# Shared expert's first groups moved among the last attention steps, and the attention preparation alternated group by group

## The chip, the cores and the metric

One core of a Trainium2 chip runs the kernel. The metric is the device time of one execution in microseconds. The engines are named as in the profile: PE (TensorE, matmuls), PEld (its weight loads), DVE (VectorE), ACT (ScalarE), POOL (GpSimd), SP (DMA queues). They run at the same time, each takes its instructions in order, and they wait for each other by semaphores.

## The reference, cut to what matters

A macaron block on x of 2048 tokens x 128: half an FFN, attention, half an FFN, each behind a layer norm.

```python
x = x + 0.5 * ffn(layernorm(x))
x = x + attn(layernorm(x))
x = x + 0.5 * ffn(layernorm(x))
# ffn: a shared expert and 8 routed ones, inner width 256, each token weighs its two best
shared = (silu(x @ sg.T) * (x @ su.T)) @ sd.T
probs = sigmoid(x @ router.T + bias); scores, idx = top_k(probs, 2); scores /= scores.sum()
out = shared + sum_e w[:, e] * ((silu(x @ gate[e]) * (x @ up[e])) @ down[e])
# attn: 4 heads of 32, 64 slots; q, k with rope; sk, sv = clip(x @ w1 @ w2 + b)
logits = (tril(q k^T) @ exp(sk)) * scale / cumsum(exp(sk));  p = softmax(logits)
o = tril((p / cumsum(exp(sv))) @ exp(sv)^T) @ v
out = (rmsnorm_per_head(o) * gnorm * silu(x @ Wg)) @ Wo
```

## The kernel before

The tokens are 16 chunks of 128 (`NC`), in four groups of four chunks (`NG`, `GT`). The FFN works on one expert and one group at a time, in two halves of the inner width. For every half unit PE makes the gate and the up projection (`unit`, L1156 to L1165, three matmuls of 128x512 each, since the float32 values are split in a high and a low float16 part), ACT takes silu of the gate (`gate_s`, L321), DVE multiplies (`hidden`, L808), ACT rounds to `h_hi` (L326), DVE makes the rest `h_lo` (`rest_of`, L814), PE projects down in two halves of twelve narrow matmuls (`down_half`, L1151), and DVE adds them to the residual, weighted per token (`add_half`, L797). The shared expert is expert 0 and needs no routing weights. On PE the order within a step is unit half 0, a down half of an older group, unit half 1, another down half. A unit waits until the product of two half units before is done (`hmul_done`), a down half until `h_lo` of its group is done and the down tile has been added.

Ahead of each stage x is normed, group by group: `moments` on DVE (L706, L710), `root` on POOL (L532, L534), `centre` on DVE (shift and the last chunks of `xn`, L717, L723), `apply` on ACT (the other chunks of `xn`, L298), `turn` on PE (four transposes, L1118), `high` on ACT (L310) and `low_part` on DVE (L730), which split the turned group into two float16 parts. For the FFN the router's small matmuls follow (`router`, L1121), then `route_z`, the sigmoid (`scores` on ACT, with a table load on either side, L331), and eight routing steps on DVE (`route_best` L749, `route_which` L755, down to `route_weights` L789), laid between the halves of the shared expert. The second FFN begins on PE only when the last residual of attention is added (`y_added`, L1170).

The preparation of attention (`prepare`) projects a turned group to the low rank, value and gate tiles on PE, copies them on ACT (L359, L362, L365) and makes `low_st` on DVE (L870). PE turns groups 0 to 2 first, each behind six idle matmuls (`keep_busy`, L1205, on zeros), then prepares group 0, turns group 3, and prepares the others. `low_ps`, `v_ps` and `g_ps` have two banks of PSUM each. POOL multiplies the gates by the norm weights (L673) and goes on to the first rotation of attention.

Attention is a pipeline over the chunks: in step i the chunks i, i-1, i-2 and i-3 are at stages front, mid, last and end (`stages`, `attention`). `attn_step` of each engine fixes the order by hand. The last three steps (16, 17, 18) only drain the pipeline. In them PE has idle matmuls by the table `BUSY`, DVE makes the moments of groups 0 to 2 in step 17 (`early_moments`), and hooks (`before`) place the first norm steps of the second FFN. Behind attention PE turns the four groups, with eight or four idle matmuls between, and runs the router, then `ffn(1)`.

## Time and profile before

| | us |
|---|---|
| median of three runs | 505.26 (504.86 to 506.14) |
| the profiled execution | 506.52 |
| its span, first to last instruction | 504.6 |
| PE busy | 457.1 (91%) |
| DVE busy | 429.7 (85%) |
| ACT busy | 297.4 (59%) |
| POOL busy | 136.9 (27%) |
| mean granted PE clock | 0.985 |

Times of the trace are microseconds from the start of the span; a duration in a timeline is that of the instruction or of the merged group. Brackets at the end of a line give the idle time of the engine just before it and what ended that. The granted clock is the share of full speed (1.00 is 2.4 GHz, 0.50 is 1.2 GHz). Matmuls overlap, so the distance of their starts says more than their own duration; on DVE and ACT too the next instruction begins some 0.1 us before the end of the one before.

### The profile page before, as it was taken

How to read it: one execution, taken by the hardware profiler on the slowest of the kernel's cores; microseconds unless marked ns; L12 is line 12 of the kernel's file. 1: busy time of each engine (PE TensorE's matmuls, PEld its weight loads, DVE VectorE, ACT ScalarE, POOL GpSimd, SP SyncE). 2: the span in 40 equal slices, each digit the busy share in tenths (PEclk: the TensorE clock that was granted, in tenths of full speed). 3: DMA queues.
4: the chain of work that ended last, by engine and by line, in shares of the span. 5: the costliest groups of instructions: out<-in, count | busy, mean ns of one | idle time of the engine just before them, and what ended most of it. 6: DMA issues, size and time to landing. Idle time of an engine off the chain costs nothing.

```text
span 504.6 us, 12378 instructions
## 1 busy us (share of the span) xinstructions
PE 457.1 (91%) x3989; PEld 320.9 (64%) x3989; DVE 429.7 (85%) x1173; ACT 297.4 (59%) x626; POOL 136.9 (27%) x183
## 2 busy tenths in 40 slices
PE   1789999999999798999999999959799999999996
PEld 0445555666666576779888898836356666666664
DVE  3589999999999963799999999754899999999996
ACT  3645555555556486687877878514555555555553
POOL 2206499900000244354645445341000000000000
PEclk9999999999999989999999999987999999999999
DMA  6101320000000000000000000000000000000002
GB/s 214 32 1 33 106 69 2 1 0 0 0 0 2 1 1 1 1 2 1 0 0 0 0 0 0 2 0 1 2 0 2 0 0 0 0 0 0 0 0 83
DMA packets 6701, 7.04 MB, mean 14 GB/s; under 512 B 818, under 2 KB 5170, under 8 KB 6676
## 3 DMA queue, kind: packets, MB, share of 16 engines
q1 hardware_dynamic: 6532, 6.33, 4.1%
q10 hardware_dynamic: 144, 0.39, 0.2%
q8 instruction: 14, 0.23, 0.2%
q14 instruction: 11, 0.09, 0.1%
HBM read 5.67 MB, written 1.05 MB: 13 GB/s over the span
## 4 chain that ended last, share of the span: by engine, by line
PE 69%; DVE 14%; ACT 7%; issue 6%; POOL 2%; DMA 1%; DVEq 0%; ACTq 0%; POOLq 0%
PE bank L1151 14%; PE bank L1165 9%; PE bank L1163 9%; PE bank L1164 9%; DVE h L808 5%; ACT gate_s L321 3%; PE bank L1205 3%; DVE h_lo L814 3%; PE bank L1344 3%; PE bank L1307 3%; PE bank L1356 2%; DVE x L797 2%; PE bank L1265 1%; PE bank L1313 1%; PE bank L1319 1%
## 5 line engine op out<-in xcount | busy, mean ns | idle before, releaser
L326 ACT ACTIVATE h_hi<-h 128x512 f16<-128x512 f32 x144 | 90.7, 630 | 131.2 <-DVE h L808 131.2
L808 DVE SCALAR_TENSOR_TENSOR h<-bank,gate_s 128x512 f32<-128x512 f32 x144 | 99.4, 690 | 26.2 <-ACT gate_s L321 18.7
L1151 PE MATMUL bank<-w_hi,h_hi 128*128 (+1 forms) x576 | 105.1, 220 | 14.1 <-DVE h_lo L814 9.4
L1163 PE MATMUL bank<-xt_hi,w_hi 128*128 128x512 f16 x288 | 110.3, 383 | 1.2 <-DVE h L808 1.2
L1164 PE MATMUL bank<-xt_hi,w_lo 128*128 128x512 f16 x288 | 110.2, 383 | 0.0
L1165 PE MATMUL bank<-xt_lo,w_hi 128*128 128x512 f16 x288 | 110.2, 383 | 0.0
L1151 PE MATMUL bank<-w_hi,h_lo 128*128 (+1 forms) x576 | 104.7, 219 | 0.0
L1151 PE MATMUL bank<-w_lo,h_hi 128*128 (+1 forms) x576 | 104.7, 219 | 0.0
L814 DVE TENSOR_TENSOR h_lo<-h,h_hi 128x512 f16<-128x512 f32 x144 | 102.2, 710 | 0.1
L797 DVE SCALAR_TENSOR_TENSOR x<-bank,wts,x 128x128 f32<-128x128 f32 x288 | 86.4, 342 | 1.0 <-PE bank L1151 0.9
L321 ACT ACTIVATE gate_s<-bank 128x512 f32<-128x512 f32 x144 | 83.5, 580 | 0.0
L1151 PEld LDWEIGHTS bank<-w_hi,h_hi 128*128 128x128 f16 x576 | 56.3, 98 | 39.2 <-DVE h_lo L814 18.3
L1151 PEld LDWEIGHTS bank<-w_lo,h_hi 128*128 128x128 f16 x576 | 56.4, 98 | 12.0
L1151 PEld LDWEIGHTS bank<-w_hi,h_lo 128*128 128x128 f16 x576 | 56.5, 98 | 0.0
L1165 PEld LDWEIGHTS bank<-xt_lo,w_hi 128*128 (+1 forms) x288 | 28.4, 99 | 34.7 <-issue 1.3
L1163 PEld LDWEIGHTS bank<-xt_hi,w_hi 128*128 (+1 forms) x288 | 28.4, 99 | 20.5 <-DVE h L808 2.1
L1164 PEld LDWEIGHTS bank<-xt_hi,w_lo 128*128 (+1 forms) x288 | 28.4, 99 | 18.1 <-issue 1.1
L635 POOL TENSOR_TENSOR state<-state_raw,blocks 128x384 f32<-128x384 f32 x15 | 15.4, 1030 | 45.1 <-PE bank L1356 45.1
L1205 PE MATMUL bank<-zero 128*128 128x384 f16 x126 | 27.5, 356 | 0.0
L532 POOL TENSOR_SCALAR var_e<-mv 128x4 f32<-128x4 f32 x12 | 3.4, 280 | 86.3 <-issue 68.2
L389 ACT ACTIVATE qk_t<-bank 96x1024 f16<-96x1024 f16 x16 | 16.3, 1019 | 12.4 <-PE bank L1265 12.4
L552 POOL TENSOR_SCALAR wsc<-wf 128x768 f32<-128x768 f32 x6 | 14.1, 2355 | 33.7 <-DVE wts L789 26.8
(164 smaller groups left out, 814.1 us busy)
## 6 DMA issues: line engine op xcount, KB each, us to landing
wf<-in_w_ffn SPq DMA_DIRECT2D x8, 384.0 KB, 3.3
x<-in_x SPq DMA_DIRECT2D x4, 256.0 KB, 4.6
out_dram<-x SPq DMA_DIRECT2D x4, 256.0 KB, 2.3
cst<-in_consts SPq DMA_DIRECT2D x1, 455.0 KB, 5.0
wf<-in_w_ffn ACTq DMA_DIRECT2D x1, 384.0 KB, 3.8
wqkvg<-in_w_qkvg SPq DMA_DIRECT2D x1, 256.0 KB
wslots<-in_w_slots SPq DMA_DIRECT2D x3, 64.0 KB
wo<-in_w_out SPq DMA_DIRECT2D x1, 64.0 KB
```

The costliest lines, as they stand in the source:

```text
L321: act.activation(gate_s[:, ih, :], gate_ps[ih][:, :], ACT.Silu, scale=1.0 / (XS * WS)).then_inc(silu_done, 1)
L326: act.activation(h_hi[:, g, ih, :], h32[:, ih, :], ACT.Copy).then_inc(hhi_done, 1)
L389: act.activation(qk_t[0:STACK, p, :, :], qk_t_ps[0:STACK, :].rearrange("p (a t) -> p a t", a=2 * H), ACT.Copy).then_inc(S["qk_t_copied"], 1)
L635: nc.gpsimd.tensor_tensor(state[:, p, :], state_raw[:, :], blocks[:, :], ALU.mult).then_inc(S["state_copied"], 1)
L797: i = nc.vector.scalar_tensor_tensor(x[:, t, :], down_ps[j][:, c % 2 * P:(c % 2 + 1) * P], wts[:, t, e:e + 1] if isinstance(e, int) else w ...
L808: nc.vector.scalar_tensor_tensor(h32[:, ih, :], up_ps[ih][:, :], HS / (XS * WS), gate_s[:, ih, :], ALU.mult, ALU.mult).then_inc(hmul_done, 1)
L814: nc.vector.tensor_tensor(h_lo[:, g, ih, :], h32[:, ih, :], h_hi[:, g, ih, :], ALU.subtract).then_inc(hlo_done, 1)
L1151: i = mm(dst, hp[:, g, ih, c * P:(c + 1) * P], wcols(wp, e, at, D), start=(k == 0), stop=(k == 3 * IH - 1))
L1163: mm(ps[:, :], wcols(w_hi, e, at, P), xt_hi[:, ts], start=True, stop=False)
L1164: mm(ps[:, :], wcols(w_lo, e, at, P), xt_hi[:, ts], start=False, stop=False)
L1165: mm(ps[:, :], wcols(w_hi, e, at, P), xt_lo[:, ts], start=False, stop=True).then_inc(done, 1)
L1205: mm(ps[:, 0:HM + 4 * DK], zero16[:, 0:P], zero16[:, :], start=True, stop=True)
```

## The change

In the seam behind attention the last two steps are no longer run by `attn_step`: `attention` ends with step 16, and each engine has the remaining links of chunks 14 and 15 written out, with the norm of the four groups and eight half units of the shared expert (all four groups) among them. The start of a half unit waits for its group alone (`xt_lo_done`). The eight differences `h_lo` of these units, and the two last routing steps, are POOL's; `route_best` and `route_which` come before the loop over experts, the other routing steps lie within the first two steps of expert 1. The idle matmuls of this seam and its early moments are gone; moments of group 0 come ahead of step 16. The turned groups now share one bank (bank 6), the router's results of the second FFN have bank 7, and ACT loads the Silu table behind step 16, then Sigmoid for the scores, then Silu again.

In the seam ahead of attention group 0 is turned within `ffn(0)`, ahead of the last two down halves; then PE alternates: turn 1, prepare 0, turn 2, prepare 1, turn 3, prepare 2, prepare 3. `low_ps` has bank 0, `v_ps` banks 1 and 2, `g_ps` bank 3. Seven idle matmuls remain there of 22.

```diff
-        xt_ps = [bank[6:8], bank[6:8], bank[2:4]]
+        xt_ps = [bank[6:8], bank[6:8], [bank[6], bank[6]]]
+        router_ps = [bank[5][:, 0:NC * ER], bank[7][:, 0:NC * ER]]
-        low_ps, v_ps, g_ps = [b[0:6 * LOW, :] for b in bank[0:2]], bank[2:4], bank[4:6]
+        low_ps, v_ps, g_ps = [bank[0][0:6 * LOW, :]] * 2, bank[1:3], [bank[3]] * 2
...
             apply(1, 0)
+            high(1, 0)
             apply(1, 1)
-            high(1, 0)
+            high(1, 1)
+            prepare(0)
             apply(1, 2)
-            high(1, 1)
+            high(1, 2)
+            prepare(1)
             apply(1, 3)
-            high(1, 2)
-            prepare(0)
             high(1, 3)
-            for g in range(1, NG):
-                prepare(g)
+            prepare(2)
+            prepare(3)
...
-            attention(act, attn_step, before)
+            attention(act, attn_step)
+            act.preload_act_table(ACT.Silu)
+            apply(2, 0)
+            copy_o(*out14)
+            high(2, 0)
+            o_square(*fifteen)
             apply(2, 1)
+            half(1, 0, 0, True, 0)
+            copy_o(*out15)
+            high(2, 1)
+            half(1, 0, 0, True, 1)
             apply(2, 2)
+            half(1, 0, 1, True, 0)
+            high(2, 2)
+            half(1, 0, 1, True, 1)
             apply(2, 3)
+            half(1, 0, 2, True, 0)
+            half(1, 0, 2, True, 1)
             high(2, 3)
+            act.preload_act_table(ACT.Sigmoid)
             scores(1)
+            half(1, 0, 3, True, 0)
+            half(1, 0, 3, True, 1)
             ffn(1)
...
             attention(pool, attn_step, before)
+            root_o(*out14)
+            gate_o(*fifteen)
+            tokens(2, 1, 2)
+            root_o(*out15)
+            tokens(2, 2, 3)
+            rest_of(IH * SPF, 0, 0)
+            tokens(2, 3, NG)
+            for u in range(1, IH * NG):
+                rest_of(IH * SPF + u, u // IH, u % IH)
+            route_weigh(1)
+            route_weights(1)
...
                 if f:
-                    with dve.Fori(1, E) as e:
+                    step(f, 1, 0, 0, (route_sum, route_inverse), False)
+                    step(f, 1, 1, 0, (route_share, route_pick))
+                    routed(f, 8)
+                    for g in range(2, NG):
+                        step(f, 1, g, 0)
+                    with dve.Fori(2, E) as e:
...
             attention(dve, attn_step, before)
+            norm_squares(*out14)
+            prob_total(*fifteen)
+            prob_scale(*fifteen)
+            norm_variance(*out14)
+            prob_invert(*fifteen)
+            centre(2, 0)
+            norm_apply(*out14)
+            mask_a(*fifteen)
+            moments(2, 1)
+            add_y(*out14)
+            low_part(2, 0)
+            norm_shares(*fifteen)
+            centre(2, 1)
+            norm_squares(*out15)
+            norm_variance(*out15)
+            moments(2, 2)
+            norm_apply(*out15)
+            hidden(1, first, 0, False)
+            add_y(*out15)
             moments(2, 3)
+            low_part(2, 1)
             centre(2, 2)
+            hidden(1, first + 1, 1, False)
+            hidden(1, first + 2, 0, False)
+            low_part(2, 2)
+            hidden(1, first + 3, 1, False)
             centre(2, 3)
+            for j in range(2):
+                add_half(1, 0, 0, j)
+                hidden(1, first + 4 + j, j, False)
             low_part(2, 3)
             route_z(1)
+            add_half(1, 0, 1, 0)
+            hidden(1, first + 6, 0, False)
+            route_best(1)
+            add_half(1, 0, 1, 1)
+            hidden(1, first + 7, 1, False)
+            route_which(1)
             ffn(1)
...
             attention(pe, attn_step)
-            keep_busy(vturn_ps, 8)
+            turn_p(*fifteen)
+            weights_a(*fifteen)
             turn(2, 0)
-            keep_busy(vturn_ps, 4)
+            turn_o(*out14)
+            out_proj(*out14)
+            outputs(*fifteen)
             turn(2, 1)
+            unit(1, 0, 0, 0, False)
+            turn_o(*out15)
+            unit(1, 0, 0, 1, False)
+            out_proj(*out15)
+            unit(1, 0, 1, 0, False)
             turn(2, 2)
+            unit(1, 0, 1, 1, False)
+            down_half(1, 0, 0, 0)
+            unit(1, 0, 2, 0, False)
+            down_half(1, 0, 0, 1)
+            unit(1, 0, 2, 1, False)
+            down_half(1, 0, 1, 0)
             turn(2, 3)
+            for g in range(NG):
+                router(1, g)
+            unit(1, 0, 3, 0, False)
+            down_half(1, 0, 1, 1)
+            unit(1, 0, 3, 1, False)
+            down_half(1, 0, 2, 0)
             ffn(1)
```

PE's part ahead of attention, and the idle matmuls:

```diff
             ffn(0)
             pe.wait_ge(ones_set, 2)
-            for g in range(NG - 1):
-                keep_busy(bank[0], 6)
-                turn(1, g)
             keep_busy(bank[0], 4)
+            turn(1, 1)
+            keep_busy(bank[0], 3)
             prepare(0)
+            turn(1, 2)
+            prepare(1)
             turn(1, 3)
-            for g in range(1, NG):
-                prepare(g)
+            prepare(2)
+            prepare(3)
```

## Rows read from the trace of the kernel before

**Rows 1.** The page: granted PE clock in 40 slices, and the chain's shares.

```profile
PEclk9999999999999989999999999987999999999999
...
PE 69%; DVE 14%; ACT 7%; issue 6%; POOL 2%; DMA 1%; DVEq 0%; ACTq 0%; POOLq 0%
```

**Rows 2.** Windows: length, busy us (instructions) of PE, PEld, DVE, ACT, POOL, clock.

```profile
170.00:175.00 5.00, 1.58 (x26) 1.44 (x27) 4.90 (x20) 2.73 (x6) 1.25 (x3) 1.00 0.01 2
175.00:176.00 1.00, 1.00 (x18) 1.00 (x18) 0.97 (x6) 0.00 (x0) 0.47 (x1) 0.90 0.00 0
176.00:179.00 3.00, 3.00 (x17) 2.06 (x15) 2.90 (x18) 1.26 (x3) 1.34 (x2) 0.50 0.00 0
...
336.00:337.00 1.00, 0.00 (x0) 0.00 (x0) 0.46 (x3) 0.26 (x1) 0.84 (x2) 0.61 0.00 0
...
341.00:346.00 5.00, 5.00 (x19) 3.19 (x18) 1.59 (x10) 1.04 (x3) 1.91 (x3) 0.50 0.00 0
346.00:347.00 1.00, 1.00 (x7) 0.65 (x6) 0.96 (x3) 0.98 (x3) 0.00 (x0) 0.77 0.00 0
```

**Rows 3.** Timeline of PE behind attention: start, duration, instruction, idle before.

```profile
340.70 0.48 PE L1366 MATMUL bank<-cst,o 128*128 128x128 f32 x1 [6.31 <-DVE o L1013]
```

**Rows 4.** Timeline of DVE, POOL and ACT behind attention.

```profile
330.67 0.86 DVE L706 BATCH_NORM_STATS2 stats<-x 128x6 f32<-128x128 f32 x4
...
334.38 0.28 DVE L992 TENSOR_TENSOR o<-bank,prob_inv 128x128 f32<-128x128 f32 x1
...
335.48 1.04 POOL L534 TENSOR_TENSOR rstd<-var_e,power 128x4 f32<-128x4 f32 x1
...
352.86 1.28 ACT L331 ACT_TABLE_LOAD   x1
354.16 0.60 ACT L321 ACTIVATE gate_s<-bank 128x512 f32<-128x512 f32 x1
```

**Rows 5.** Timeline of DVE and PE at the start of expert 1.

```profile
372.07 0.61 DVE L797 SCALAR_TENSOR_TENSOR x<-bank,wts,x 128x128 f32<-128x128 f32 x2 [0.39 <-PE bank L1151]
...
374.69 0.38 PE L1163 MATMUL bank<-xt_hi,w_hi 128*128 128x512 f16 x1
375.33 0.38 PE L1163 MATMUL bank<-xt_hi,w_hi 128*128 128x512 f16 x1
...
380.85 0.38 PE L1163 MATMUL bank<-xt_hi,w_hi 128*128 128x512 f16 x1
...
382.81 0.38 PE L1163 MATMUL bank<-xt_hi,w_hi 128*128 128x512 f16 x1
```

**Rows 6.** The chain in order of time: start, us, what.

```profile
359.82 2.18 DVE top_at L755 x18
...
367.28 0.67 PE bank L1151 x12
```

**Rows 7.** Timeline ahead of attention: PE, ACT and POOL.

```profile
174.93 0.22 PE L1151 MATMUL bank<-w_hi,h_hi 128*128 128x128 f16 x1 [3.07 <-DVE x L797]
...
191.41 0.60 ACT L365 ACTIVATE gate_raw<-bank 128x512 f32<-128x512 f32 x1
...
190.09 1.69 POOL L673 TENSOR_TENSOR gates<-gate_raw,gn 128x128 f32<-128x128 f32 x4 [0.29 <-ACT gate_raw L365]
192.08 1.69 POOL L673 TENSOR_TENSOR gates<-gate_raw,gn 128x128 f32<-128x128 f32 x4 [0.29 <-ACT gate_raw L365]
```

**Rows 8.** Groups over the whole run: busy us, mean ns of one, idle before.

```profile
L808 DVE SCALAR_TENSOR_TENSOR h<-bank,gate_s 128x512 f32<-128x512 f32 x144 | 99.4, 690 | 26.2 <-ACT gate_s L321 18.7 <-PE bank L1165 6.5
L326 ACT ACTIVATE h_hi<-h 128x512 f16<-128x512 f32 x144 | 90.7, 630 | 131.2 <-DVE h L808 131.2
L298 ACT ACTIVATE xn<-x,shift,rstd 128x128 f32<-128x128 f32 x32 | 13.6, 483 | 12.9 <-DVE shift L717 12.8
```

**Rows 9.** Groups of DVE from 55 to 95 us, while POOL split weights.

```profile
L814 DVE TENSOR_TENSOR h_lo<-h,h_hi 128x512 f16<-128x512 f32 x19 | 16.0, 843 | 0.0
```

**Rows 10.** Groups of DVE from 105 to 145 us, POOL idle.

```profile
L814 DVE TENSOR_TENSOR h_lo<-h,h_hi 128x512 f16<-128x512 f32 x20 | 13.6, 682 | 0.0
```

More of the change, by code:

```diff
@@ L313, in step, with half @@
             def step(f, e, g, first):
-                s = SPF * f + NG * e + g
                 for ih in range(IH):
+                    half(f, e, g, first, ih)
+            def half(f, e, g, first, ih):
+                    s = SPF * f + NG * e + g
                     u = IH * s + ih
@@ L333, in ffn @@
             def ffn(f):
-                for g in range(NG):
-                    step(f, 0, g, True)
-                    if f == 0 and g == 1:
-                        split_expert(1)
+                if f == 0:
+                    for g in range(NG):
+                        step(f, 0, g, True)
+                        if g == 1:
+                            split_expert(1)
                 if f:
@@ L477, in attn_step @@
                     copy_q(*front)
-            def before(i):
-                if i == NC + 1:
-                    act.preload_act_table(ACT.Sigmoid)
-                if i == NC + 2:
-                    apply(2, 0)
             act.preload_act_table(ACT.Sigmoid)
@@ L662, in attn_step, with before, rest_of, route_weigh @@
                     gate_o(*last)
-            def before(i):
-                if i == NC + 2:
-                    tokens(2, 0, 2)
+            def before():
+                tokens(2, 0, 1)
+            def rest_of(u, g, ih):
+                pool.wait_ge(hhi_done, u + 1)
+                nc.gpsimd.tensor_tensor(h_lo[:, g, ih, :], h32[:, ih, :], h_hi[:, g, ih, :],
+                                        ALU.subtract).then_inc(hlo_done, 1)
+            def route_weigh(f):
+                pool.wait_ge(route_step, 8 * f + 6)
+                for k in range(2):
+                    i = nc.gpsimd.tensor_tensor(pick[:, k, :, :], pick[:, k, :, :],
+                                                share[:, :, k:k + 1].broadcast_to([P, NC, ER]), ALU.mult)
+                i.then_inc(route_step, 1)
+            def route_weights(f):
+                pool.wait_ge(route_step, 8 * f + 7)
+                pool.wait_ge(added, 2 * SPF)
+                nc.gpsimd.tensor_tensor(wts[:, :, 1:E], pick[:, 0, :, :], pick[:, 1, :, :], ALU.add).then_inc(route_step, 1)
             tokens(1, 0, NG)
@@ L1059, in attn_step, with before @@
                     mask_s(*front)
-            def before(i):
-                if i == NC + 2:
-                    centre(2, 0)
-                    centre(2, 1)
+            def before():
+                moments(2, 0)
             moments(0, 0)
@@ L1168, in ffn @@
                 pe.wait_ge(wlo0_done, 1)
[L1169 to L1171 removed]
+                for g in range(NG if f == 0 else 0):
                     unit(f, 0, g, 0, g == 0)
@@ L1478, in attention @@
         step(2 * k + 1, 5)
-    for i in range(NC, NC + 3):
-        if before:
-            before(i)
-        step(i, i)
+    if before:
+        before()
+    step(NC, NC)
 def kernel(**inputs):
```

131 lines of the change are left out of this document (60 added, 71 removed).

## The prediction

> **What bounds the kernel now.** I read the page's chain first: TensorE (PE) holds 69% of it, so inside the experts the kernel is bound by matmuls, and only the seams between stages can give much [rows 1]. Then I looked for the seams where PE is not full. In the loop over experts a half step (six wide matmuls and twelve narrow ones) takes 1.96 us, from 380.85 to 382.81, all of it PE work [rows 5]. The seams are two: 171.7 to 192 us, between the first FFN and attention, and 327 to 371 us, between attention and the second FFN.
>
> In the second seam PE stands for 6.31 us until the last chunk's normed output is there, and its clock goes to half (1.2 GHz) at 336 to 337 us and comes back to 2.4 GHz at 346 to 347 us, after five full microseconds of work [rows 2, 3]. Then the shared expert runs, and the vector engine (DVE) does routing between its halves: 16 maxima 1.18 us in the list, 16 index searches 2.18 us [rows 6]. The routed weights are there only when the addition of 372.07 begins, and the third half of expert 1 starts at 374.69. I use the seventh half of expert 1, at 382.81, as the mark: everything behind it is PE-bound and the same in both kernels [rows 5].
>
> In the first seam PE waits 3.07 us at 174.93, the clock is at half from 176 to 179, and attention can start when GpSimd (POOL) has made the last gates, 1.69 us from 192.08, right behind the activation of 191.41 [rows 2, 7].
>
> **Seam two, part by part.** Removed: three early moments (0.86 us of statistics and their aggregation; together they fill the 3.71 us from 330.67 to 334.38 but for one short addition, so 1.2 each) ahead of the last share of chunk 15 [rows 4]; all idle matmuls there; the wait of the FFN for the last residual. Added: one switch of activation tables (three instead of two), and waits. Moved: eight shared half units (U0 to U7) among the last links of chunks 14 and 15, their differences h_lo to POOL, and the two last routing steps to POOL. I walk the links on the clock of the old trace, because the steps before are the same. The moments of group 0, now on DVE and POOL ahead of attention's own step 16, cost 0.2 us there: most of the 1.2 us falls into waits.
>
> Link 1. Probabilities, transposes, scaling, mask, turn(2,0), outputs: o1 of chunk 15 is ready at 333.4 instead of 334.7 [rows 4]. Link 2. POOL does gate_o first and the root of group 1 after it (0.43 [rows 7], then 1.04 [rows 4] behind a small addition of some 0.3), so DVE, which has centre(2,1) next, stands until 335.3; behind it are queued the squares of chunk 15. Then centre 0.6, apply 2 x 0.48 [rows 4, 8], and turn(2,1): PE has had nothing from 333.0 to 336.5. That is an idle stretch like the 3.07 us of the first seam and half of the 6.31 here, and both were followed by the half clock [rows 2, 3, 7]; so I take the half clock from 336 on. turn(2,1) 1.0, U0 2 x 1.29 = 2.6 (three matmuls 0.64 us at full clock [rows 5], doubled). Link 3. U0's product 0.65, h_hi 0.63 [rows 8], copy_o; the projection of chunk 15 stands on PE behind U1 and runs at 342.45, when I let the clock be back, the old trace needing about five full microseconds [rows 2]. The last residual addition follows, then moments(2,3) 1.2, low_part(2,1) 0.6, centre(2,2) 0.6, product of U1 0.6, h_hi 0.63, apply(2,2) 0.95: turn(2,2) at 348.25. U2 waits for low_part(2,1) until 345.0, and PE is busy 1.3 of 5.4 us: the clock falls a second time. Link 4. turn 1.0, U3 2.6, product of U3 done at 352.7, centre(2,3), apply(2,3), U4 and U5 with the clock back at about 353.4; products of U4 and U5 done at 355.5 and 357.4; high(2,3) and low_part(2,3) 1.3 each with its wait, to 359.35; router 0.4, z 0.3, scores 0.3, table load 1.28 [rows 4], gate of U6 0.6, its product done at 363.0. Link 5 is DVE alone: maxima 1.18, addition 0.55, product 0.6, searches 2.18, and then the first four half rounds of expert 1, 7.2 us (four additions of 0.52, four products and three differences of 0.6, four small routing steps of 0.1 to 0.4), with 0.3 of waits: 375.0. POOL then weighs and adds, three operations of 128x128 at 0.43 each (1.69 for four [rows 7]) with waits, 1.6 us, and DVE stands; addition, product, difference 1.75, narrow matmuls 0.65: the seventh half of expert 1 starts at 379.0, against 382.81 [rows 5]. Gain 3.8 us.
>
> POOL's differences (128x512) are not in the old trace; 4 x 0.43 = 1.7 us is the bound from above, and the product's 0.69 on DVE the one from below [rows 7, 8]. At 1.7 the one that is needed first, of U1, is still done before the matmuls that read it, so they cost nothing; I take 1.3.
>
> For the table loads: the row shows 1.28 us and the next activation 1.30 us after the load began [rows 4]. The Trainium skill (ScalarE: Activation LUTs, What ACT_TABLE_LOAD costs) adds a drain of about 1.38 us to each switch. By that the Sigmoid and the Silu load in link 4 would take some 2.5 us more and the gain of this seam would be 1.3 us; the row shows no such drain, and I take the row.
>
> **Seam one.** The change turns group 0 ahead of the last narrow matmuls, moves PE's preparation of a group in front of the next turn, and leaves g_ps and low_ps one bank each. DVE: the difference of unit 71 goes 1.2 us earlier, which lets nothing run sooner, since the narrow matmuls also wait for the addition. apply(1,1) is ready at 177.3 and turn(1,1) done at 178.0, where the old kernel was at 180.9. But from there one round is serial: projections of a group 1.99 us (the distance of the gates' rows [rows 7]), its gate activation 0.6, only then the next group's apply, 3 x 0.48 less overlap = 1.25, and its turn 0.6, with waits 4.55 us. Two rounds and two projections more bring the last gate activation to 192.35, against 192.0 [rows 7]: 0.35 us lost with a full clock. PE is again without work for 1.8 us until 173.55 and 0.6 after it, so half clock as in the old kernel from about 176 [rows 2]; now the first projections lie in it and behind the idle matmuls that run at half speed: 1.0 more. I take +1.4 us. Ends: -0.3 (a round shorter by the waits I counted) and +4 (the two idle stretches of 1.85 us in front of turn(1,2) and turn(1,3) bring the half clock again and one group's projections take 4.0 instead of 2.0).
>
> **Sum.** 3.8 - 1.4 = 2.4 us less. The profiled execution took 506.52 us with a span of 504.6; it becomes 504.1 with a span of 502.2. The median of the runs is 505.26, so I forecast 502.9 us.
>
> **The rivals.** *The clock stays up* (or returns sooner): seam two then goes link by link without doubled matmuls; U2 starts at 342.8, not 345.0, and the seventh half at 375.5: 7.3 us gained; seam one costs 0.35. Time 505.26 - 7.0 = 498.3. For it: the half units put much more PE work here than the idle matmuls did. Against: 3.5 us without any work, and the rows of both seams.
>
> *The clock falls in the preparation* (slower). Its place are the two idle stretches of 1.85 us in seam one. If both are followed by the half clock, the projections of groups 1 and 2 take 2.0 us more each, seam one costs 5.4, and the first steps of attention, whose idle matmuls are the only cover against it, begin at half clock: 1.5 to 3 us. With the 3.8 of seam two: 508.3. It decides from a loss of 3.8 us in seam one. For it: 3.07 us of waiting were enough at 174.93 [rows 2, 7]. Against: 1.85 is less, with 2.6 us of full work between.
>
> *DVE and POOL get in each other's way.* While POOL split weights, h_lo on DVE took 843 ns in the mean, and 682 later [rows 9, 10]; now POOL works beside DVE in links 3 to 5. With 0.16 us on a dozen operations, and POOL's routing steps at twice 0.43, the DVE-bound link 5 is some 2.2 us longer: 505.1, no change. This is also the case where the change does not do what it says: the shared expert is early, but expert 1 still waits for the weights.
>
> **How the numbers follow.** Forecast 45% (own range 501.0 to 504.2), clock up 20%, DVE and POOL 20%, slower 15%. The range goes from 499.0 to 507.0: below it lies the middle of the first rival, above it that of the slower one. A measurement of this kernel can tell about 0.3% (1.5 us) from no change. Faster by more: 0.39 of the forecast, 0.20, and 0.06 of the third case, 0.65. Within: 0.06 + 0.14 + 0.03 = 0.23. Slower: 0.12.
>
> **What would show it.** Right: the granted clock at half somewhere in 336 to 342 and again in 347 to 353; PE idle about 3.5 us in front of turn(2,1), released by ACT and behind it POOL; the last gate activation of the preparation at 193 to 194; expert 1's seventh half at 380 to 381 (379.0 plus seam one's loss). Wrong: a clock at full in all of 327 to 355 (first rival), the last gate later than 196 or attention starting at half clock (second), h_lo on POOL over 1.7 us and DVE operations next to it lengthened (third). Not covered: a wait between copy_o and the half units that I have read wrongly; each of those is in order on its engine, so an error of one place costs 1 to 2 us.

## The result

| | before | after |
|---|---|---|
| median of 20 runs each, us | 506.0 (504.3 to 506.97) | 503.58 (501.25 to 506.19) |
| ratio after to before, 95% interval | | 0.9957 [0.9945, 0.9968] |
| profiled execution: time, span, us | 506.52, 504.6 | 501.25, 499.4 |
| granted TensorE clock, mean over the span | 0.985 | 0.986 |

The change makes the kernel 0.43% faster (2.2 us of 506 by the ratio; the two medians differ by 2.4). The forecast was 2.4 us, and the time lies inside its range. It is 0.7 us above the forecast 502.9 because that was reckoned from a median of three runs, 505.26, and the median of 20 is 506.0. The profiled execution of after is the fastest of its 20, so its trace shows more gain (5.2 us of span) than the median has. Much of what follows explains that gap: in most executions of after the clock is at half for longer than in the profiled one.

From the page of after: the granted clock in 40 slices of 12.5 us, and the costliest group of units' products. They answer to [rows 1] and [rows 8].

```profile
PEclk9999999999999999999999999987899999999999
...
L849 DVE SCALAR_TENSOR_TENSOR h<-bank,gate_s 128x512 f32<-128x512 f32 x144 | 99.4, 690 | 30.3 <-ACT gate_s L325 22.6
```

In [rows 1] the clock has a dip at the first seam (slice 15) and at the second (slices 27 and 28). Here the first dip is missing, and the second is one slice wider (27 to 29). The rows of the windows name it exactly (length, busy us of PE, PEld, DVE, ACT, POOL, then the clock); they answer to [rows 2].

```profile
334.00:335.00 1.00, 0.00 (x0) 0.00 (x0) 0.00 (x0) 0.00 (x0) 0.92 (x2) 0.55 0.00 0
335.00:340.00 5.00, 3.65 (x11) 1.99 (x12) 2.42 (x14) 1.47 (x3) 2.46 (x4) 0.50 0.00 0
340.00:341.00 1.00, 1.00 (x5) 0.42 (x3) 0.69 (x1) 0.16 (x1) 0.00 (x0) 0.53 0.00 0
341.00:344.00 3.00, 1.18 (x7) 0.50 (x5) 1.71 (x10) 1.61 (x4) 1.24 (x2) 1.00 0.00 0
344.00:345.00 1.00, 0.45 (x2) 0.20 (x3) 1.00 (x5) 0.00 (x0) 0.92 (x2) 0.67 0.00 0
345.00:347.00 2.00, 2.00 (x6) 0.54 (x4) 0.59 (x1) 1.38 (x4) 0.94 (x2) 0.50 0.00 0
347.00:348.00 1.00, 1.00 (x6) 0.89 (x6) 0.47 (x1) 0.50 (x2) 0.48 (x1) 0.62 0.00 0
348.00:358.00 10.00, 8.21 (x110) 5.64 (x108) 5.50 (x15) 7.00 (x12) 4.62 (x4) 1.00 0.01 2
358.00:361.00 3.00, 3.00 (x18) 1.89 (x17) 1.23 (x5) 2.19 (x3) 0.00 (x0) 0.50 0.00 0
```

Three falls to 1.2 GHz: 334 to 341, 344 to 348, and one from 358 on. Summed over windows of 1 us as 2 x (1 - clock), that is 6.8, 3.4 and 3.4 us, 13.7 in all; the kernel before has 10.2 here, from 336 to 347.

The second seam on the clock, PE, DVE, ACT and POOL (start, duration, instruction, idle before). It answers to [rows 3] and [rows 4].

```profile
333.05 0.29 DVE L1038 TENSOR_TENSOR o<-bank,prob_inv 128x128 f32<-128x128 f32 x1
...
333.42 0.45 POOL L663 TENSOR_TENSOR o<-o,gates 128x128 f32<-128x128 f32 x1 [3.39 <-DVE o L1038]
333.83 0.23 POOL L546 TENSOR_SCALAR var_e<-mv 128x4 f32<-128x4 f32 x1
334.15 1.04 POOL L548 TENSOR_TENSOR rstd<-var_e,power 128x4 f32<-128x4 f32 x1
335.22 0.17 DVE L758 SCALAR_TENSOR_TENSOR shift<-mv,rstd 128x4 f32<-128x4 f32 x1 [1.88 <-POOL rstd L548]
...
336.35 1.12 PE L1192 MATMUL bank<-cst,xn 128*128 128x128 f32 x4 [3.34 <-ACT xn L298]
```

The stand of 6.31 us [rows 3] has become one of 3.34 us, ahead of the transposes of group 1. Read back from there: POOL multiplies the output with the gate, then makes the root, DVE stands 1.88 us for it, then come DVE's and ACT's parts of the group, then PE.

The start of expert 1 in after; it answers to [rows 5].

```profile
374.92 0.61 DVE L838 SCALAR_TENSOR_TENSOR x<-bank,wts,x 128x128 f32<-128x128 f32 x2 [1.43 <-POOL wts L697]
...
376.86 0.23 PE L1227 MATMUL bank<-w_hi,h_hi 128*128 x1 [1.20 <-DVE h_lo L855]
...
377.54 0.38 PE L1241 MATMUL bank<-xt_hi,w_hi 128*128 128x512 f16 x1
```

The seventh half starts at 377.54, against 382.81 [rows 5]: 5.27 us earlier. From there to the end of the span both kernels take the same, 121.79 us before and 121.86 after.

### The profile page after: what moved, and what is told of

It reads as the page before. It is cut to its first block and busy times, and to the rows that moved or that the text cites. A ratio compares the mean times of both kernels' runs of the same rounds, so it can differ in the third digit from the quotient of the medians.

```text
span 499.4 us, 12217 instructions
## 1 busy us (share of the span) xinstructions
PE 447.6 (90%) x3920; PEld 314.1 (63%) x3920; DVE 423.4 (85%) x1162; ACT 299.0 (60%) x627; POOL 146.7 (29%) x194
## 5 line engine op out<-in xcount | busy, mean ns | idle before, releaser
L1241 PE MATMUL bank<-xt_hi,w_hi 128*128 128x512 f16 x288 | 111.6, 388 | 2.6 <-DVE xt_lo L771 2.6
L855 DVE TENSOR_TENSOR h_lo<-h,h_hi 128x512 f16<-128x512 f32 x136 | 96.7, 711 | 0.1
L1227 PEld LDWEIGHTS bank<-w_hi,h_hi 128*128 128x128 f16 x576 | 56.3, 98 | 36.0 <-DVE h_lo L855 12.5
L1227 PEld LDWEIGHTS bank<-w_lo,h_hi 128*128 128x128 f16 x576 | 56.5, 98 | 12.5 <-issue 0.3
L1192 PE MATMUL bank<-cst,xn 128*128 128x128 f32 x48 | 10.4, 355 | 20.5 <-ACT xn L298 20.4
```

The lines of the kernel that those rows point to most:

```text
L855: nc.vector.tensor_tensor(h_lo[:, g, ih, :], h32[:, ih, :], h_hi[:, g, ih, :], ALU.subtract).then_inc(hlo_done, 1)
L1227: i = mm(dst, hp[:, g, ih, c * P:(c + 1) * P], wcols(wp, e, at, D), start=(k == 0), stop=(k == 3 * IH - 1))
L1241: mm(ps[:, :], wcols(w_hi, e, at, P), xt_hi[:, ts], start=True, stop=False)
```

## One ruler for all kernels

Executions of the same instructions differ by up to 0.9 us before the first seam begins. So I measure each seam by two rows of its own trace. Seam one goes from the PE row that waits 0.40 us for DVE's last difference but one of the first FFN to the first slot logits of attention. Seam two goes from the last but one output projection to the seventh half of expert 1. PE's timeline of before:

```profile
170.35 0.23 PE L1151 MATMUL bank<-w_hi,h_hi 128*128 128x128 f16 x1 [0.40 <-DVE h_lo L814]
...
192.64 0.38 PE L1252 MATMUL bank<-wslots_st,low_st 98*128 98x512 f16 x1
...
325.25 0.49 PE L1371 MATMUL bank<-wo,o_t 128*128 128x128 f32 x2 [0.37 <-ACT o_t L452]
```

and of after:

```profile
169.85 0.23 PE L1227 MATMUL bank<-w_hi,h_hi 128*128 128x128 f16 x1 [0.40 <-DVE h_lo L855]
...
192.57 0.38 PE L1331 MATMUL bank<-wslots_st,low_st 98*128 98x512 f16 x1
...
325.18 0.49 PE L1450 MATMUL bank<-wo,o_t 128*128 128x128 f32 x2 [0.37 <-ACT o_t L457]
```

Length of each seam in the profiled execution of each kernel, with the us at half clock in it (summed as above), and the median of all its runs:

| kernel | seam one (half clock) | seam two (half clock) | median us | ratio to before |
|---|---|---|---|---|
| before | 22.29 (3.4) | 57.56 (10.2) | 506.0 to 506.3 | 1 |
| after | 22.72 (0) | 52.36 (13.7) | 503.58 | 0.9957 |
| e1 seam two only | 22.27 (3.4) | 53.69 (17.0) | 503.48 | 0.9944 |
| e2 seam one only | 22.73 (0) | 57.51 (10.2) | 507.21 | 1.0008 |
| e3 idle matmuls back | 23.92 (3.4) | 53.54 (10.2) | 501.23 | 0.9888 |
| e4 root ahead of gate | 22.72 (0) | 51.08 (13.7) | 502.77 | 0.9931 |
| e5 routing on VectorE | 23.91 (3.4) | 54.91 (23.9) | 503.12 | 0.9941 |
| e6 seam one kept warm | 22.72 (0) | 55.68 (23.9) | 503.82 | 0.9952 |
| e7 all kept warm | 22.72 (0) | 49.06 (0) | 498.03 | 0.984 |
| e8 seam two alone, warm | 22.28 (3.4) | 49.04 (0) | 497.54 | 0.9829 |
| e9 before kept warm | 21.29 (0) | 54.89 (0) | 502.53 | 0.9927 |
| e10 warm, root behind gate | 22.72 (0) | 50.42 (0) | 499.81 | 0.9872 |
| e11 warm, first seam as before | 21.29 (0) | 48.50 (0) | 496.63 | 0.981 |
| e12 warm, two tiles | 22.32 (0) | 49.05 (0) | 497.65 | 0.983 |

Intervals stand with the experiments. "Warm" says that idle matmuls, matmuls on zeros whose result nobody reads, fill PE's stands so that the clock stays up. The kernels before e7 in the table have other falls of the clock from one execution to the next, so their row is one execution and not the median. The runs of after show it: their mean clock goes from 0.986 (501.25 us) to 0.972 (506.19 us). That is 14 us more at half clock (2 x 0.014 x some 500) for 4.9 us of time, 0.35 us for each us at half clock; a line through all 20 gives 0.27. Their median clock is 0.981, so the execution in the middle has some 5 us more at half clock than the profiled one. The kernels with both seams at a full clock spread by 0.2 to 0.8 us.

## The experiments

### The two seams apart: e1 and e2

The kernel before takes up one seam's edits alone. e1 has all of the change but the preparation of attention; e2 has only that. Of its edit, the tiles and PE's order are shown; the turn of group 0 within `ffn(0)` and the orders of ACT and DVE go with them.

```diff
-        low_ps, v_ps, g_ps = [b[0:6 * LOW, :] for b in bank[0:2]], bank[2:4], bank[4:6]
+        low_ps, v_ps, g_ps = [bank[0][0:6 * LOW, :]] * 2, bank[1:3], [bank[3]] * 2
...
-            for g in range(NG - 1):
-                keep_busy(bank[0], 6)
-                turn(1, g)
-            keep_busy(bank[0], 4)
-            prepare(0)
-            turn(1, 3)
-            for g in range(1, NG):
-                prepare(g)
+            keep_busy(bank[0], 4)
+            turn(1, 1)
+            keep_busy(bank[0], 3)
+            prepare(0)
+            turn(1, 2)
+            prepare(1)
+            turn(1, 3)
+            prepare(2)
+            prepare(3)
```

> The change with its seam between attention and the second FFN alone; the preparation ahead of attention as before. My theory (seam two gives 3.8 us, seam one costs 1.4 with half clock or 0.4 with full): about 3.8 us or 0.75% less than before, ratio 0.9925, which is faster than the whole change (0.9957). Rival (seam one is neutral or a gain, and seam two brings only what the whole change does, 2.2 us): ratio 0.9955 or more.

Measured: 503.48 us, ratio 0.9944 [0.9927, 0.996], 2.8 us less than before. The forecast ratio, 0.9925, lies just outside the interval and the rival's 0.9955 inside it. In the profiled execution (502.81 us) the seam is 57.56 - 53.69 = 3.87 us shorter, with 17.0 us at half clock in it.

> The change with its seam ahead of attention alone. My theory: 0.4 to 1.4 us slower than before, ratio 1.001 to 1.003, the last gate activation 0.3 to 1.5 us later against the end of the first FFN. Rival (alternating the groups helps, as it starts projections 4 us earlier): 0.998 or less.

Measured: 507.21 us, ratio 1.0008 [0.9997, 1.002], 0.4 us more than before, at the lower edge of what was expected. The interval includes 1, so the runs alone show no loss; the traces have the first seam 0.44 us longer (22.73 against 22.29). So the gain is the second seam's alone. In the medians both terms of the sum came out smaller than forecast (3.8 and 1.4), and the net was nearly the same.

### Clock or order in the second seam: e3

The changed kernel with 45 idle matmuls in the second seam:

```diff
             outputs(*fifteen)
+            keep_busy(bank[0], 18)
             turn(2, 1)
...
             out_proj(*out15)
+            keep_busy(bank[0], 12)
             unit(1, 0, 1, 0, False)
+            pe.wait_ge(S["logit_scaled"], NC)
+            keep_busy(bank[4], 7)
             turn(2, 2)
...
-            for g in range(NG):
+            for g in range(NG - 1):
                 router(1, g)
+            pe.wait_ge(hmul_done, IH * SPF + 5)
+            keep_busy(bank[0], 8)
+            router(1, 3)
```

> The whole change, with 45 matmuls on zeros put in PE's waits of seam two: 18 ahead of the turn of group 1, 12 ahead of the third half unit, 7 ahead of the turn of group 2, 8 ahead of the last router matmuls. They compute nothing. My theory (the half clock costs about 3.4 us in this seam): granted clock 1.00 through 327 to 358, and 2.5 to 4 us less than the whole change, ratio to before about 0.989. Rival (the links wait for DVE, ACT and POOL, so PE's clock does not matter): the clock stays up but the time is that of the whole change, 0.9957; or slower, if the idle matmuls stand in front of ready work.

Measured: 501.23 us (499.27 to 504.55), ratio 0.9888 [0.9869, 0.9906], by the ratios 3.5 us less than the changed kernel. Its profiled execution is the slowest of its five (504.55 us, mean clock 0.986); the other four have a mean clock of 0.997 to 1.000 and take 499.27 to 501.28 us. So the slow one isn't typical, but it shows what the idle matmuls leave open. The windows:

```profile
176.00:179.00 3.00, 3.00 (x23) 2.40 (x21) 2.93 (x16) 1.26 (x3) 1.15 (x3) 0.52 0.00 0
...
330.00:339.00 9.00, 8.04 (x34) 6.57 (x34) 4.98 (x21) 3.28 (x7) 1.98 (x5) 0.50 0.00 0
...
340.00:376.00 36.00, 32.46 (x285) 19.63 (x283) 24.43 (x116) 20.04 (x37) 12.81 (x13) 1.00 0.00 1
```

Behind 340 us the clock stays up, so the idle matmuls do what they were put in for. The full clock from 327 us on that was expected isn't there in this execution. It has fallen in the first seam too, from the same instructions that run at a full clock in the traces of after, e2 and e4. Seam one is then 23.92 us long and not 22.72. And in the second seam it fell at 329 us, ahead of all idle matmuls, where the change has taken those of the last attention steps away.

### The root in front of the gate product: e4 and e10

```diff
             root_o(*out14)
-            gate_o(*fifteen)
             tokens(2, 1, 2)
+            gate_o(*fifteen)
```

> The whole change, with one exchange on POOL: the root of group 1 ahead of the gating of chunk 15. My theory (in the trace after the change DVE stands 1.88 us at the centring of group 1, released by this root, and PE 3.34 us behind it): DVE's stand falls to under 0.3 us, the turn of group 1 starts 1.7 us earlier, and 1 to 2 us are gained, 0.992 to 0.994 against before; more if the clock then stays up. Rival (another wait ends just behind it, the normed output of chunk 15 through the projection): the turn is earlier, the end less than 0.5 us.

Measured: 502.77 us, ratio 0.9931 [0.9913, 0.995], 1.3 us less than the changed kernel, as expected, though the two intervals touch. In the timeline of e4 DVE centres right behind its product and stands for nothing:

```profile
335.00 0.29 DVE L1038 TENSOR_TENSOR o<-bank,prob_inv 128x128 f32<-128x128 f32 x1 [0.47 <-PE bank L1435]
335.20 0.15 DVE L758 SCALAR_TENSOR_TENSOR shift<-mv,rstd 128x4 f32<-128x4 f32 x1
```

Whether those 1.3 us are the chain's or the clock's was open, so the step was taken back with the clock held up:

> As the run with both seams kept warm, but with GpSimd's product with the gate ahead of the root of group 1, as in the changed kernel. At a half clock the early root gave 1.3 us. If the root leads the chain to the transposes of group 1 also at a full clock: 1.0 to 1.6 us more than with both seams kept warm, ratio 0.986 to 0.9872. If the stand for the root mattered only because it let the clock fall (rival): within 0.3 us, 0.9834 to 0.9846.

Measured: 499.81 us, ratio 0.9872 [0.9857, 0.9887], by the ratios 1.6 us more than e7 (0.984, below). PE's timeline of e10, then of e7:

```profile
333.69 1.47 PE L1287 MATMUL bank<-zero 128*128 128x384 f16 x8
337.20 0.66 PE L1192 MATMUL bank<-cst,xn 128*128 128x128 f32 x4 [2.05 <-ACT xn L298]
```

```profile
332.95 1.46 PE L1287 MATMUL bank<-zero 128*128 128x384 f16 x8
335.11 0.66 PE L1192 MATMUL bank<-cst,xn 128*128 128x128 f32 x4 [0.69 <-ACT xn L298]
```

The stand differs by 2.05 - 0.69 = 1.36 us, and the length of seam two by the same 1.36 (50.42 against 49.06). The root leads the chain whatever the clock does.

### Routing's last steps: e5

```diff
-            route_weigh(1)
-            route_weights(1)
...
                     step(f, 1, 1, 0, (route_share, route_pick))
+                    route_weigh(f)
+                    route_weights(f)
                     routed(f, 8)
```

The first two lines leave POOL's list, the other two come into DVE's.

> The changed kernel with the last two steps of the second routing (weighing and weights) put back on VectorE, where the kernel before has them; nothing else differs. In the trace of the changed kernel VectorE's first addition of a down half with the weights of the second FFN stands 1.43 us for GpSimd's weights. If that stand reaches the end: the addition no longer waits for GpSimd, VectorE pays the two steps itself (about 0.7 us), and the time falls by 0.3 to 0.7 us against the changed kernel, ratio to the kernel before 0.9943 to 0.9951. If the stand is absorbed by the down halves queued behind it (rival): within 0.3 us of the changed kernel, 0.9951 to 0.9963.

Measured: 503.12 us (500.85 to 506.11), ratio 0.9941 [0.9919, 0.9964]. The interval holds both theories; the clock's spread covers the step. DVE's timeline of e5 shows the price by itself:

```profile
377.90 0.49 DVE L815 TENSOR_TENSOR pick<-cst,top_af 128x128 f32<-128x128 f32 x2
378.42 0.49 DVE L822 TENSOR_TENSOR pick<-pick,share 128x128 f32<-128x128 f32 x2
378.94 0.29 DVE L828 TENSOR_TENSOR wts<-pick 128x128 f32<-128x128 f32 x1
379.27 0.61 DVE L836 SCALAR_TENSOR_TENSOR x<-bank,wts,x 128x128 f32<-128x128 f32 x2
```

From the picks to the addition it is 379.27 - 377.90 = 1.37 us. In after it is 1.91 us (373.01 to 374.92), with two hand-overs and POOL's 0.78 and 0.45. So the move to POOL costs 0.54 us where DVE has nothing else to do. e11 has it back on DVE and a full clock, and its seam two is 0.54 us shorter than e8's (48.50 against 49.04).

### Clock or order in the first seam: e6 and e12

```diff
                 if f == 0:
+                    pe.wait_ge(hmul_done, IH * SPF - 1)
+                    pe.wait_ge(ones_set, 2)
+                    keep_busy(bank[0], 6)
                     turn(1, 0)
+                    keep_busy(bank[0], 3)
...
             prepare(0)
+            pe.wait_ge(added, 2 * SPF)
+            keep_busy(bank[4], 8)
             turn(1, 2)
             prepare(1)
+            keep_busy(bank[4], 8)
             turn(1, 3)
```

> The changed kernel with 25 idle matmuls in the first seam's stands: 6 ahead of and 3 behind the transposes of group 0, 8 ahead of those of group 1's successor and 8 ahead of those of group 3. The same instructions showed 3.4 us at half clock there in one trace and none in three others. If the clock of the first seam costs time in a part of the executions: no half clock between 168 and 206 us, and 0.3 to 1.0 us less than the changed kernel, ratio 0.9937 to 0.9951. If the round of the preparation (rooted on the low part, not on TensorE's speed) sets the seam: within 0.3 us, 0.9951 to 0.9963. If the idle matmuls stand in the way of the transposes, slower than that.

Measured: 503.82 us (503.04 to 504.63), ratio 0.9952 [0.9936, 0.9968]: no difference to the changed kernel that these runs can show. The first seam is at a full clock and 22.72 us long, as in after. But the second seam of this execution has 23.9 us at half clock (328 to 346, 348 to 352 and 362 to 366), with e5's the longest of all:

```profile
329.00:345.00 16.00, 12.29 (x44) 8.69 (x45) 7.07 (x32) 5.16 (x13) 5.75 (x8) 0.50 0.00 0
...
362.00:366.00 4.00, 4.00 (x23) 2.39 (x22) 2.29 (x19) 2.86 (x4) 0.90 (x1) 0.57 0.01 4
```

Its instructions there are those of after. Only where and how long the clock is down differs, from 328 us and not from 334, and seam two takes 55.68 us and not 52.36. So 10.2 us more at half clock cost 3.32 us.

e12 asks what is left of the first seam's loss at a full clock. To e7 it adds a second tile each for the low part and the gate projection (the waits for a free tile, and for the bank of the last idle matmuls, are set to match):

```diff
-        low_ps, v_ps, g_ps = [bank[0][0:6 * LOW, :]] * 2, bank[1:3], [bank[3]] * 2
+        low_ps, v_ps, g_ps = [bank[0][0:6 * LOW, :], bank[4][0:6 * LOW, :]], bank[1:3], [bank[3], bank[5]]
```

> As the run with both seams kept warm, with the rounds of the preparation overlapping: two PSUM tiles in turn for the low part and two for the gate projection, in place of one each, so that group g waits for the readers of group g-2 and not of g-1. If the first seam loses 0.4 us by rounds that are serial on the one tile: 0.3 to 0.8 us less than that run, ratio 0.9823 to 0.9834. If the chain of transposes and splits sets the rounds and not the tile (rival): within 0.3 us of it, 0.9834 to 0.9846.

Measured: 497.65 us, ratio 0.983 [0.9817, 0.9843], 0.4 us less than e7 by medians, at the edge of what they can tell. Seam one is 22.32 us long against 22.72. ACT's timeline of e12 shows where the 0.40 comes from, and what is left:

```profile
180.60 0.60 ACT L370 ACTIVATE gate_raw<-bank 128x512 f32<-128x512 f32 x1
181.10 1.25 ACT L298 ACTIVATE xn<-x,shift,rstd 128x128 f32<-128x128 f32 x3
183.09 0.60 ACT L310 ACTIVATE xt_hi<-bank 128x512 f16<-128x512 f32 x1 [0.75 <-PE bank L1192]
183.74 0.59 ACT L364 ACTIVATE low_st<-bank 96x512 f16<-96x512 f32 x1
184.41 0.60 ACT L367 ACTIVATE v_all<-bank 128x512 f32<-128x512 f32 x1
185.08 0.60 ACT L370 ACTIVATE gate_raw<-bank 128x512 f32<-128x512 f32 x1
185.57 1.25 ACT L298 ACTIVATE xn<-x,shift,rstd 128x128 f32<-128x128 f32 x3
```

The middle round is 4.47 us (181.10 to 185.57) with two tiles and with one. It is ACT's list: three copies of 0.6 for a group, then the next group's 1.25, then 0.75 us in which ACT stands for PE's transposes, then the rounding of the turned group. It doesn't wait for PE's projections, nor for the tile. The tile comes in only between the last two groups, where no transposes lie between: in e7 ACT stands 0.46 us ahead of the last low part, here it doesn't.

### Both seams at a full clock: e7, e8, e9, e11

e7 is the changed kernel with e4's edit, e6's idle matmuls and these in the second seam:

```diff
+            pe.wait_ge(S["v_summed"], NC)
+            pe.wait_ge(S["vslot_copied"], NC)
+            keep_busy(vturn_ps, 4)
             turn_p(*fifteen)
+            keep_busy(vturn_ps, 4)
             weights_a(*fifteen)
...
             outputs(*fifteen)
+            keep_busy(bank[0], 8)
             turn(2, 1)
```

and the 12, 7 and 8 of e3.

> The changed kernel with idle matmuls in the stands of both seams (25 in the first; in the second 4 ahead of the last transposed probabilities, 4 ahead of the last weighting, 8 ahead of the transposes of group 1, 12 ahead of the third shared half unit, 7 ahead of the transposes of group 2, 8 ahead of the last router group) and with GpSimd's root of group 1 ahead of its product with the gate. By the theory that the lost part of the second seam's gain is the half clock and the stand for the root: no half clock from 168 to 370 us, the seventh half of expert 1 at 374 to 375.5, 3.5 us (idle matmuls) plus 1.3 (root) plus 0.3 to 1 (first seam) less than the changed kernel, so 498 to 499.2, ratio 0.984 to 0.9865. If idle matmuls and the earlier root remove the same loss (rival): 499.8 to 501, 0.9875 to 0.99.

Measured: 498.03 us (497.77 to 498.48), ratio 0.984 [0.9825, 0.9855]. The seventh half of expert 1 starts at 374.35. From 333 to 376 us the clock is at full:

```profile
333.00:376.00 43.00, 37.50 (x329) 22.41 (x329) 29.93 (x130) 23.49 (x43) 15.17 (x18) 1.00 0.01 2
```

e8 is e7 with the first seam of the kernel before, so the edit of e2 taken back:

```diff
-            keep_busy(bank[0], 4)
-            turn(1, 1)
-            keep_busy(bank[0], 3)
-            prepare(0)
...
+            for g in range(NG - 1):
+                keep_busy(bank[0], 6)
+                turn(1, g)
+            keep_busy(bank[0], 4)
+            prepare(0)
+            turn(1, 3)
+            for g in range(1, NG):
+                prepare(g)
```

> As the run with both seams kept warm, but with the first seam as in the kernel before (its order, its tiles, its idle matmuls), so that it differs from that run by the first seam alone. If alternating group by group loses 0.4 us (as the serial rounds have it, and no more once the clock stays up): 0.2 to 0.8 us less than that run, 0.983 to 0.9855. If the old order pays with the clock what the new one pays with rounds (the kernel before has 3.4 us at half clock at 175 us): within 0.3 us of it. If the new order with a full clock is the faster one: over 0.3 us more.

Measured: 497.54 us, ratio 0.9829 [0.9813, 0.9845], 0.5 us less than e7 by medians. The old first seam is better by 0.44 us (22.28 against 22.72), though it has 3.4 us at half clock and the new one none. The old order pays with the clock and the new one with rounds, and the rounds cost more.

The other question is what the kernel before could have won from the clock. That is e9:

```diff
                 down_half(f, E - 1, NG - 2, 1)
+                if f == 0:
+                    pe.wait_ge(hmul_done, IH * SPF - 1)
+                    pe.wait_ge(ones_set, 2)
+                    keep_busy(bank[0], 16)
                 for j in range(2):
...
-(NC + 1, "outputs"): 6
+(NC + 1, "outputs"): 42
```

> The kernel before with 52 more idle matmuls: 16 in its stand of 3.07 us ahead of the last down halves of the first FFN and 36 in its stand of 6.31 us ahead of the last transposed output. Its trace has 3.4 us at half clock from 175 us and 10.2 us from 336 us. If what the change gains is work moved into a stand, the kernel before has little to win from the clock, since TensorE waits there for the others: 0.5 us in the first seam and 0.5 to 1.5 in the second, so 504 to 505.5, ratio 0.9955 to 0.9985, and the second seam of the change is worth 6 to 8 us at a full clock. If the clock is most of it (rival): 499 to 501.5, ratio 0.986 to 0.99.

Measured: 502.53 us (502.4 to 502.56), ratio 0.9927 [0.9913, 0.994]. That is 3.6 us less, where 0.6 to 2.1 were expected and the rival had 4.6 to 7.1. Neither theory fits. 1.00 us is the first seam's (21.29 against 22.29), 2.67 the second's (54.89 against 57.56). PE's timeline of e9, where [rows 3] has its stand of 6.31 us:

```profile
332.78 6.01 PE L1209 MATMUL bank<-zero 128*128 128x384 f16 x36
339.26 0.33 PE L1370 MATMUL bank<-cst,o 128*128 128x128 f32 x1 [0.47 <-DVE o L1013]
```

The transposed output is at 15.46 us behind its anchor (339.26 - 323.80) where before it was at 15.45 (340.70 - 325.25): the idle matmuls made nothing ready sooner. All of the 2.67 us lie behind it: the transposes of group 0 come 17.78 us behind the anchor and not 19.67, those of group 3 21.69 and not 24.34. So 1.89 us of it are there when the first transposes start. PE's timeline of before, and ACT's, show what lies between:

```profile
336.74 0.88 ACT L298 ACTIVATE xn<-x,shift,rstd 128x128 f32<-128x128 f32 x2 [1.74 <-DVE shift L717]
...
342.36 2.77 PE L1205 MATMUL bank<-zero 128*128 128x384 f16 x8
344.92 1.06 PE L1118 MATMUL bank<-cst,xn 128*128 128x128 f32 x4
```

Group 0 was ready at 337.6, and the transposes come right behind eight idle matmuls (three more stand ahead of the output projection, at 340.97). An idle matmul takes 0.32 us here and 0.16 in e9, by the distance of their starts: 1.8 us for the eleven. So most of what the half clock costs the kernel before lies in idle matmuls that stand in front of ready work. How fast it is without those eleven was not run.

The 52 idle matmuls of e9 alone are worth more than the change is (0.9927 against 0.9957, intervals apart). At a full clock on both sides the change is worth 502.53 - 499.81 = 2.7 us (e9 to e10, which has the changed kernel's order).

e11 puts the best of each together, on e8: the 16 idle matmuls of e9 and the two routing steps of e5.

```diff
                 down_half(f, E - 1, NG - 2, 1)
+                if f == 0:
+                    pe.wait_ge(hmul_done, IH * SPF - 1)
+                    pe.wait_ge(ones_set, 2)
+                    keep_busy(bank[0], 16)
...
-            route_weigh(1)
-            route_weights(1)
...
                     step(f, 1, 1, 0, (route_share, route_pick))
+                    route_weigh(f)
+                    route_weights(f)
                     routed(f, 8)
```

> The second seam of the change kept warm with the early root, routing's last two steps on VectorE, and the first seam as in the kernel before with 16 idle matmuls in its stand of 3.07 us. Against the run with the second seam alone kept warm: 0.3 to 0.7 us less for the 3.4 us at half clock at 175 us, and 0 to 0.4 less for the stand for GpSimd's weights, so 496.5 to 497.2, ratio 0.981 to 0.9825. If neither reaches the end: the same as that run, 0.983.

Measured: 496.63 us, ratio 0.981 [0.9797, 0.9824], 0.9 us less than e8 by medians (their intervals touch); by the traces 0.99 in the first seam and 0.54 in the second. It is the fastest kernel of this study, 9.5 us under before and 6 us under e9. It takes the change's second seam, with the root first and the weighing on DVE, and leaves the first seam as it was, with the clock held up in both.

## Why the prediction was right, point by point

**The sum.** Forecast 2.4 us, measured 2.2. In the medians its terms were each too large: seam two 3.8 against 2.8 (e1, 2.0 to 3.7 by its interval), seam one 1.4 against 0.4 (e2, -0.2 to 1.0). The errors cancelled, and that the net is so close is luck. The order of the links was right; what was wrong was the clock, in three places that follow.

**Links 1 and 2: right.** o1 of chunk 15 at 333.05 (forecast 333.4), DVE stands for the root to 335.22 (335.3), the stand of PE ends at 336.35 (336.5). e4 and e10 show that this stand leads the chain.

**The half clock in the second seam: right that it comes, wrong where.** Forecast from 336 to 342 and from 347 to 353. Measured in after: 334 to 341, 344 to 348, and a third fall at 358 that no step had. In e1, e3, e4 and e5 the clock has fallen by 329 or 330 already, and in e6 by 328, in the last attention step. The forecast took away "all idle matmuls there" and priced nothing ahead of 336 us. Some of them stood inside the last attention steps (`BUSY` at `NC` to `NC + 2`), where those traces have the clock down. In the second seam of the kernel before, and of e2 and e9 that share it, no profile has a fall ahead of 336 us. This is the step of the forecast that failed. That these idle matmuls were the cover is argued and not shown: no run puts them back alone, and four of e3's five executions, without them, have a mean clock of 0.997 or more, so at most some 3 us at half clock in all.

**The price of a fall: too high.** The forecast had some 12 us at half clock and let them cost 3.5 us (7.3 - 3.8). The profiled execution of after has 13.7 us of it and is 52.36 - 50.42 = 1.94 us longer in this seam than e10, the same order at a full clock. So it gains 5.20 us and not 3.8. The place is link 4: the clock was to be back at 353.4 and was at 348, and the product of the fifth half unit, forecast for 355.5, is done at 353.33:

```profile
352.64 0.69 DVE L849 SCALAR_TENSOR_TENSOR h<-bank,gate_s 128x512 f32<-128x512 f32 x1 [0.84 <-ACT gate_s L325]
```

In the median execution more and earlier half clock takes that back, and seam two comes to 2.8. For the same reason the sign "seventh half at 380 to 381" was missed: it is 377.54 here.

**The walk without the clock: right to 0.2 us in the second seam.** The first rival ("the clock stays up") put the gain of the second seam at 7.3 us. With the clock held up (e10) it is 57.56 - 50.42 = 7.14 us. Its time as forecast was 498.3; e10's ratio on the forecast's own base gives 505.26 x 0.9872 = 498.8. Its condition didn't come by itself: the half units didn't hold the clock up.

**POOL's steps.** h_lo on POOL was taken at 1.3 us; it takes 1.16 (eight of them):

```profile
L684 POOL TENSOR_TENSOR h_lo<-h,h_hi 128x512 f16<-128x512 f32 x8 | 9.2, 1156 | 14.6 <-ACT h_hi L330 14.6
```

The stand of DVE for the weights was put at 1.6 us and is 1.43. Weighed against DVE doing the work, the move costs 0.54 us. The prediction charged the stand and never asked what the old place would cost.

**The table loads: the row was right.** A load on 327.90, and the next activation 1.30 us behind its start; another behind the scores, 1.29 us:

```profile
358.36 1.28 ACT L335 ACT_TABLE_LOAD   x1
359.65 0.60 ACT L325 ACTIVATE gate_s<-bank 128x512 f32<-128x512 f32 x1
```

The Trainium skill (ScalarE: Activation LUTs, What ACT_TABLE_LOAD costs) adds a drain of about 1.38 us to the load; by that the activation would, as an estimate, begin at some 361.0. This trace doesn't agree, and a gain of 1.3 us in the seam, which that rule gave, is under the interval of e1.

**Seam one.** The loss by serial rounds was put at 0.35 us and is 0.43 (22.72 against 22.29). The round was put at 4.55 and is 4.47. The loss by the clock was put at 1.0 us and is 1.19 and 1.20 where it comes (e5, e3), but it comes only in a part of the executions; in three traces of the new order without idle matmuls for it (after, e2, e4) it didn't. The mechanism was right, and the term was wrong in taking it for every execution. So with its sign, the last gate activation at 193 to 194: counted from the start of the seam in before, it ends at 192.45 in after and at 193.64 and 193.63 in e3 and e5. What the 0.43 hides is that the old order had 1.00 us of clock loss of its own (e9): at a full clock on both sides the new order loses 1.43 us.

**The rivals.** "The clock falls in the preparation" had its place in the two stands ahead of groups 2 and 3. In no trace is the clock at half there. Where it falls in this seam it is at 175 or 176, behind the first stand. "DVE and POOL get in each other's way" isn't seen either. DVE's products from 330 to 376 us, where POOL makes its differences and roots, take what they take in [rows 8]:

```profile
L849 DVE SCALAR_TENSOR_TENSOR h<-bank,gate_s 128x512 f32<-128x512 f32 x13 | 9.0, 689 | 8.4 <-ACT gate_s L325 5.8 <-PE bank L1243 2.4
```

What was true in it, that expert 1 still waits for the weights, was in the forecast.

## What to carry to other kernels

When a change fills or moves a stand of TensorE, list the idle matmuls that it removes one by one and ask of each which stretch lost its cover, the stretch ahead of the change too. Here filling the stands again was worth 4.3 us (after to e10, 0.9957 to 0.9872), more than the change. Ask also which idle matmuls stand in front of work that is ready, for at half clock they take twice as long. And measure the kernel before with its clock held up beside the changed one with its clock held up, or the clock's luck is read as the order's merit. Moving a step to a free engine pays only while the giver has other work: two hand-overs and a slower engine turned 0.8 us of DVE into a stand of 1.4.

## What the runs showed of the hardware

- The clock falls behind the same stand in some executions and not in others: the new first seam had 3.4 us at half clock in e3 and e5, and none in after, e2 and e4, where the stands ahead of it are the same 1.73 and 0.68 to 0.69 us.
- A us at half clock has no fixed price. In the second seam 13.7 us cost 1.94 (after against e10, 0.14 for each), 10.2 us cost 3.12 where they lie from 329 to 340 (e3 against e10, 0.31), and 10.2 more cost 3.32 (e6 against after, 0.33). In the kernel before's second seam 10.2 us cost 2.67 (e9), some 4 of them under the stand of PE for DVE that ends at 340.70.
- Idle matmuls cost nothing where they end before the awaited data: 36 in a stand of 6.31 us moved the next instruction by 0.01 us. Ahead of ready work each takes 0.16 us at a full clock and 0.32 at half (e9 and before).
- GpSimd's subtraction of 128x512 takes 1.16 us where VectorE takes 0.68, and VectorE's products in the same stretch kept their 0.69.
